# A graph network: unit matrix on VectorE, the usual path behind the branch, two tiles of A zeroed ahead, row groups of one tile at the end, and a shorter last half strip of A

### Which function is being tuned?

```python
edge_index = jnp.stack([src, dst])
x = _layernorm(x + _L0_gnn_ref(x, edge_index, edge_weight, ...))         # segment_sum(w * (x @ W)[dst], src) + b
x = _layernorm(x + _L1_gnn_ref(x, src, dst, edge_weight, ...))           # relu([x, segment_sum(w * x[dst], src)] @ W + b)
x = _layernorm(x + _L2_gnn_ref(x, src, dst, edge_weight, ...))           # (1+eps)*x + segment_sum(x), two dense + batch norm
x = _layernorm(x + _L3_gnn_ref(x, src, dst, ...))                        # three dense layers with segment_max over edges
```

### What was edited?

- `ident_b` is made on VectorE: a scan counts 1 to 128 along each row, a DMA lays the count of row 0 across the partitions, and a comparison writes the unit matrix. Before, GpSimd made a float32 unit matrix and ScalarE copied it.
- Two tiles of A are zeroed ahead of the loads of x and W0 instead of five. The fills for the list of layer 3 move from behind all tiles of A to behind W0.
- The flag is inverted, and the usual path on GpSimd is now the first branch of `If`.
- The row groups of layer 0 are 5, 5, 4, 4, 3, 2, 1, 1 tiles instead of 5, 5, 5, 5, 3, 2.
- In layers 1 and 2 the second half of the last strip has 248 columns instead of 320 (the nodes end at 3125).

```diff
@@ -25,6 +25,7 @@
 NG = NT // GT
 GC = GT * P
 PIECE = GC // 2
+LAST_PIECE = -(-(N - (NG - 1) * GC - PIECE) // 8) * 8
 SLOTS0 = 2 * GT
 
 BLOCKS, CB = 28, 14
@@ -36,7 +37,7 @@
 BACK = FAR - 1
 PADS_PER_NODE = 3
 
-GROUPS0 = [range(0, 5), range(5, 10), range(10, 15), range(15, 20), range(20, 23), range(23, NT)]
+GROUPS0 = [range(0, 5), range(5, 10), range(10, 14), range(14, 18), range(18, 21), range(21, 23), range(23, 24), range(24, NT)]
 
 AROUND = BACK + CB + BACK
 QUARTERS = 4
@@ -373,7 +375,8 @@
             eng.sem_inc(tick[name], 1)
 
         EARLY, LATE = range(2), range(2, GT)
-        AHEAD = GT
+
+        AHEAD = 2
         N_WEIGHT_LOADS = len(weights) - 1 + len(rows) + len(cols)
 
         Z = {"L1": 0, "prep": 1}
@@ -470,10 +473,14 @@
 
             sp.dma_start(dstH[:, :], halo(dst_flat, BACK + CH + FAR)).then_inc(halo_in, 16)
             sp.dma_start(srcH[:, :], halo(src_flat, BACK + CH)).then_inc(halo_in, 16)
+
+            sp.wait_ge(counted, 1)
+            sp.dma_start(own_no[:, :], count[0:1, :], allow_slow_non_contiguous=True
+                         ).then_inc(own_no_in, 16)
             sp.dma_start(dst_b[:, :, :], dst_blocks.rearrange("p (b e) -> p b e", b=BLOCKS)).then_inc(edges_in, 16)
             sp.dma_start(src_b[:, :, :], src_blocks.rearrange("p (b e) -> p b e", b=BLOCKS)).then_inc(edges_in, 16)
             sp.dma_start(w_b[:, :, :], w_blocks.rearrange("p (b e) -> p b e", b=BLOCKS)).then_inc(edges_in, 16)
-            sp.dma_start(eps1[:, :], eps.rearrange("(a b) -> a b", a=1).to_broadcast([P, 1])).then_inc(eps_in, 16)
+            sp.dma_start(eps1[:, :], eps.rearrange("(a b) -> a b", a=1).to_broadcast([P, 1])).then_inc(edges_in, 16)
 
             sp.wait_ge(zeros_ready, 1)
             sp.dma_start(A_rows[NP:NP + 1, :].rearrange("o (p c) -> (o p) c", p=P), AT[:, 0, 0:NT]).then_inc(a_zeroed[0], 16)
@@ -481,23 +488,22 @@
                 if t == AHEAD:
 
                     full = N // P
-                    sp.wait_ge(x_zero, 1)
+                    sp.wait_ge(fills_ready, 1)
                     sp.dma_start(XA[:, 0:full, :], x[0:full * P, :].rearrange("(t p) d -> p t d", p=P)).then_inc(x_in, 16)
                     sp.dma_start(XA[0:N - full * P, full, :], x[full * P:N, :]).then_inc(x_in, 16)
                     sp.dma_start(W0s[:, :, :], weights[0][1]).then_inc(w0_in, 16)
-                    for c in range(AHEAD // GT):
-                        sp.wait_ge(a_zeroed[c], 16 * (GT + (c == 0)))
+                    sp.wait_ge(fills_ready, 2)
+                    sp.dma_start(IL[0:CELLS, :].rearrange("(p c) o -> p (c o)", p=P), empty[:, :]).then_inc(il_zeroed, 16)
+                    sp.dma_start(IL[LIST0:LIST0 + CAP, :].rearrange("(p c) o -> p (c o)", p=P), pad_keys[:, :]).then_inc(il_zeroed, 16)
+                    for g, cell in enumerate((CELLS, LIST0 + CAP)):
+                        sp.dma_start(IL[cell:cell + 1, :], guards[0:1, g:g + 1]).then_inc(il_zeroed, 16)
+                    sp.wait_ge(a_zeroed[0], 16 * (AHEAD + 1))
                     sp.sem_inc(tiles_zero, AHEAD)
                 if t > AHEAD:
 
-                    sp.wait_ge(a_zeroed[(t - 1) // GT], 16 * ((t - 1) % GT + 1))
+                    sp.wait_ge(a_zeroed[(t - 1) // GT], 16 * ((t - 1) % GT + 1 + (t <= GT)))
                     sp.sem_inc(tiles_zero, 1)
                 sp.dma_start(A_rows[t * P:(t + 1) * P, :], AT[:, 0, :]).then_inc(a_zeroed[t // GT], 16)
-            sp.wait_ge(fills_ready, 1)
-            sp.dma_start(IL[0:CELLS, :].rearrange("(p c) o -> p (c o)", p=P), empty[:, :]).then_inc(il_zeroed, 16)
-            sp.dma_start(IL[LIST0:LIST0 + CAP, :].rearrange("(p c) o -> p (c o)", p=P), pad_keys[:, :]).then_inc(il_zeroed, 16)
-            for g, cell in enumerate((CELLS, LIST0 + CAP)):
-                sp.dma_start(IL[cell:cell + 1, :], guards[0:1, g:g + 1]).then_inc(il_zeroed, 16)
             for l in range(LAYERS3):
                 fill = AT[:, 0, 0:D].rearrange("p (h n) -> p h n", h=FH) if l < 2 else RT[:, :, 0:P]
                 sp.dma_start(S[l][NONE_ROW:NONE_ROW + P, :].rearrange("p (h n) -> p h n", h=FH), fill).then_inc(zero_row_in, 16)
@@ -627,7 +633,7 @@
                                pattern=[[-1, P]], channel_multiplier=1).then_inc(pool_const, 1)
             pool.affine_select(out=upto[:, :], in_=ones[:, :], compare_op=ALU.is_ge, fill=0.0, base=0,
                                pattern=[[1, P]], channel_multiplier=-1).then_inc(pool_const, 1)
-            pool.memset(XA[:, NT - 1, :], 0.0).then_inc(x_zero, 1)
+            pool.memset(XA[:, NT - 1, :], 0.0).then_inc(fills_ready, 1)
             pool.memset(eps_col[:, :], EPS)
             pool.memset(RT[:, :, :], -HUGE)
             pool.memset(empty[:, :], NOTHING)
@@ -648,7 +654,7 @@
             pool.partition_all_reduce(reach_all[:, :], reach[:, :], P, bass.bass_isa.ReduceOp.max).then_inc(reach_ready, 1)
 
             pool.wait_ge(flag_ready, 1)
-            serial = pool.value_load(reach_i[0:1, BLOCKS:BLOCKS + 1], min_val=0, max_val=1)
+            fast = pool.value_load(reach_i[0:1, BLOCKS:BLOCKS + 1], min_val=0, max_val=1)
 
             def scatter(t):
 
@@ -809,14 +815,7 @@
                 pool.wait_ge(scattered[b % S_TURNS], 16 * CB * (b // S_TURNS + 1))
                 pool.sem_inc(blocks_done, 1)
 
-            with pool.If(serial):
-                scatter_serially()
-                pool.sem_inc(blocks_done, BLOCKS)
-                take_list()
-                for l in range(LAYERS3):
-                    gather_list(l)
-                    pool_serially(l)
-            with pool.Else():
+            with pool.If(fast):
                 for b in range(BLOCKS):
                     zeroed(b)
                     for t in range(b * CB, (b + 1) * CB):
@@ -829,6 +828,13 @@
                 for l in range(LAYERS3):
                     gather_list(l)
                     list_ends(l)
+            with pool.Else():
+                scatter_serially()
+                pool.sem_inc(blocks_done, BLOCKS)
+                take_list()
+                for l in range(LAYERS3):
+                    gather_list(l)
+                    pool_serially(l)
 
         @block.vector
         def _(v):
@@ -847,6 +853,8 @@
 
 
 
+            v.wait_ge(pool_const, 1)
+            v.tensor_tensor_scan(count[:, :], ones[:, :], ones[:, :], 0.0, ALU.mult, ALU.add).then_inc(counted, 1)
             v.wait_ge(halo_in, 32)
             link(v.tensor_scalar(pool_lo[:, :], srcH[:, :], float(BY_TILE), None, ALU.mult))
             v.tensor_scalar(pool_hi[:, :], pool_lo[:, :], TILE_SHIFT + 1, None, ALU.logical_shift_right)
@@ -855,6 +863,9 @@
                                         op0=ALU.add, op1=ALU.max))
             link(v.scalar_tensor_tensor(out=pool_key[:, :], in0=dstH[:, 0:BACK + CH], scalar=float(NPOOL), in1=pool_of[:, :],
                                         op0=ALU.mult, op1=ALU.add))
+            v.wait_ge(counted, 1)
+            v.wait_ge(own_no_in, 16)
+            v.tensor_scalar(ident_b[:, :], count[:, :], own_no[:, 0:1], None, ALU.is_equal).then_inc(ident_ready, 1)
             piece = CH // QUARTERS
             for q in range(QUARTERS):
                 own = pool_key[:, BACK + q * piece:BACK + (q + 1) * piece]
@@ -869,7 +880,7 @@
             link(v.tensor_tensor(seg_a[:, :], dst_own, dstH[:, BACK + FAR:BACK + FAR + CH], ALU.is_ge))
             link(v.tensor_tensor(eq[:, :], eq[:, :], seg_a[:, :], ALU.max))
             v.tensor_reduce(col[:, 0:1], eq[:, :], AX.X, ALU.max)
-            v.wait_ge(edges_in, 16 * 3)
+            v.wait_ge(edges_in, 16 * 4)
 
             def by_block(X):
                 return X.rearrange("p (b e) -> p b e", b=BLOCKS)
@@ -903,7 +914,7 @@
             v.wait_ge(reach_ready, 1)
             link(v.tensor_scalar(reach[0:1, 0:BLOCKS], reach_all[0:1, 0:BLOCKS], 1.0, 1.0, ALU.mult, ALU.add))
             v.tensor_copy(reach_i[:, 0:BLOCKS], reach[0:1, 0:BLOCKS])
-            v.tensor_copy(reach_i[:, BLOCKS:BLOCKS + 1], reach_all[0:1, BLOCKS:BLOCKS + 1]).then_inc(flag_ready, 1)
+            v.tensor_scalar(reach_i[:, BLOCKS:BLOCKS + 1], reach_all[0:1, BLOCKS:BLOCKS + 1], -1.0, 1.0, ALU.mult, ALU.add).then_inc(flag_ready, 1)
 
             for g, ks in enumerate(GROUPS0):
                 last = v.tensor_scalar(need[:, g, :], reach_all[0:1, BLOCKS + 1:], -float(ks[-1]), None, ALU.is_ge)
@@ -961,7 +972,6 @@
             v.tensor_scalar(neg_other[:, :], neg_other[:, :], float(-SRC), None, ALU.add)
             for b in range(2, BLOCKS):
                 rank(b)
-            v.wait_ge(eps_in, 16)
             link(v.tensor_scalar(eps1[:, :], eps1[:, :], 1.0, None, ALU.add))
 
             def take_list():
@@ -1487,8 +1497,6 @@
                 last.then_inc(r_ready, 1)
 
 
-            act.wait_ge(pool_const, 2)
-            act.activation(ident_b[:, :], ident[:, :], ACT.Copy).then_inc(ident_ready, 1)
             act.wait_ge(quarter_summed, QUARTERS)
             for t in range(NT):
```

(18 more changed lines are left out.)

### Where does the old version spend its time?

One profiled execution on the slowest core, in us unless ns is written; L12 is line 12 of the kernel. 1 busy time (PEld: TensorE's weight loads), 2 busy tenths in 40 slices (PEclk: granted clock), 3 DMA queues, 4 the chain that ended last, 5 costly groups with the idle time before them and its releaser, 6 DMA issues. The chain is left out here.

```text
span 2323.9 us, 30180 instructions
## 1 busy us (share of the span) xinstructions
PE 1826.9 (79%) x9970; PEld 1385.6 (60%) x9970; DVE 1367.8 (59%) x2502; ACT 580.7 (25%) x1196; POOL 1302.5 (56%) x1300
## 2 busy tenths in 40 slices
PE   3329465499789998899977778878999898898894
PEld 3218354388789997888865545435765346564363
DVE  7992010012744555533355367999378996579995
ACT  0100000000354453455544423222311002211015
POOL 2777777777776777777100135672545723456631
PEclk8759687799899999999988889999999999999997
DMA  8774213134355553555531356896567853667722
GB/s 339 304 281 148 85 57 114 49 122 142 103 159 145 146 147 98 138 146 141 149 115 32 115 207 251 286 326 231 180 213 248 274 199 103 203 224 264 267 63 71
DMA packets 173342, 400.01 MB, mean 172 GB/s; under 512 B 46165, under 2 KB 80006, under 8 KB 169750
## 3 DMA queue, kind: packets, MB, share of 16 engines
q1 hardware_dynamic: 124358, 333.20, 42.9%
q0 software_dynamic: 48848, 65.06, 9.9%
HBM read 268.92 MB, written 129.21 MB: 171 GB/s over the span
## 5 line engine op out<-in xcount | busy, mean ns | idle before, releaser
L1889 PE MATMUL bank<-o_ring,h_parts 126*128 126x392 bf16 x3600 | 653.8, 333 | 87.0 <-DVE XA L1265 53.0
L742 POOL DMA_INDIRECT rings<-pool_in,list_src x408 | 405.9, 995 | 423.3 <-DVE rings L1277 208.1
L1889 PEld LDWEIGHTS bank<-o_ring,h_parts 126*128 126x128 bf16 x3600 | 339.4, 98 | 378.5 <-DVE XA L1265 125.2
L716 POOL DMA_INDIRECT places_and_list<-il_val,il_idx x392 | 429.2, 1095 | 135.8 <-issue 133.0
L1265 DVE TENSOR_TENSOR XA<-bank,XA 128x784 f32<-128x784 f32 x456 | 435.5, 966 | 64.2 <-PE bank L1889 63.8
L657 POOL DMA_INDIRECT adjacency<-total,place_i x392 | 377.4, 963 | 131.8 <-issue 117.6
L1042 DVE TENSOR_TENSOR lo_ring<-a_ring,hi_ring 128x640 fp32r<-128x640 f32 x250 | 204.3, 826 | 265.7 <-ACT x_hi_ring L1468 261.0
L1749 PE MATMUL bank<-hi_ring,x_hi_ring 128*128 128x320 f32 x1000 | 234.2, 316 | 26.8 <-DVE lo_ring L1042 18.2
L1462 ACT ACTIVATE hi_ring<-a_ring 128x640 fp32r<-128x640 f32 x250 | 184.3, 737 | 228.9 <-DMA a_ring<-adjacency 199.7
L1751 PE MATMUL bank<-lo_ring,x_hi_ring 128*128 128x320 f32 x1000 | 231.7, 313 | 0.0
L1753 PE MATMUL bank<-hi_ring,x_lo 128*128 128x320 f32 x1000 | 231.2, 313 | 0.0
(11 more groups left out here) (273 smaller groups left out, 1910.8 us busy)
## 6 DMA issues: line engine op xcount, KB each, us to landing
a_ring<-adjacency SPq DMA_DIRECT2D x315, 320.0 KB
running_max<-rings SPq DMA_DIRECT2D x102, 512.0 KB, 3.8
adjacency<-AT SPq DMA_DIRECT2D x25, 1600.0 KB, 5.5
o_ring<-picks SPq DMA_DIRECT2D x50, 784.0 KB, 6.3
o_ring<-places SPq DMA_DIRECT2D x25, 784.0 KB, 7.6
picks<-o_ring SPq DMA_DIRECT2D x25, 784.0 KB, 6.0
a_ring_b<-adjacency SPq DMA_DIRECT2D x60, 320.0 KB, 4.9
h_rows<-pool_in SPq DMA_DIRECT2D x75, 125.0 KB
```

The costliest lines, as they stand in the source:

```text
L716: pool.indirect_dma_start(out=IL, out_offset=bass.IndirectOffsetOnAxis(ap=il_idx[:, t:t + 1], axis=0), in_=il_val[:, t:t + 1], in_offset=N ...
L742: pool.indirect_dma_start(out=g_ring[:, u, :], out_offset=None, in_=H[l], in_offset=bass.IndirectOffsetOnAxis(ap=list_src[:, t:t + 1], axis=0)
L1889: last = pe.matmul(out[o], h_parts[0:ROWS, m % H_SLOTS, part, f * P:(f + 1) * P], o_ring[0:ROWS, m % O_SLOTS, cols[o]], start=part == 0 an ...
```

### What were the times without the change?

| | |
|---|---|
| time, median of 3 runs | 2328.08 us (2322.1 to 2329.49) |
| time of the profiled execution | 2325.77 us |
| its span | 2323.9 us |
| granted TensorE clock, mean | 0.91 |
| TensorE busy | 1826.9 us (79%) |
| VectorE busy | 1367.8 us (59%) |
| GpSimd busy | 1302.5 us (56%) |
| ScalarE busy | 580.7 us (25%) |

### What happened to the run time?

The kernel now needs 0.88% less time.

The changed kernel takes 2308.15 us (median of 8 runs, 2300.44 to 2312.82) against 2327.56 us for the kernel before (8 runs). The ratio is 0.9912, 95% interval 0.9897 to 0.9927: 19.4 us in the medians, faster by 0.9%. The profiled execution took 2310.31 us with a span of 2308.8 us and a mean clock of 0.909, 15.1 us less than the span before.

A forecast was written before the change was run, and what follows sets the result against it. Until about 575 us a relay of VectorE, GpSimd and TensorE was taken to bound the kernel, then TensorE in two later aggregations. Savings of 10 + 2.3 + 8.5, about 21 us, gave 2307 us, between 2297 and 2319.

The forecast's parts named there:

- the start: Start of the relay up to the first scatter: earlier counting and a shorter gap before scattering, together 10 us.
- the two other terms: End of the scatter, 2.3 us, and fewer columns in the two later aggregations, 8.5 us.
- The unit matrix: Relay start: VectorE makes the matrix earlier, so its third comparison can start near 13 us, 7 to 8 us sooner.
- The gap between the first places and the first scatter: GpSimd begins scattering 5.7 us after the first places; some is the far branch, 2 to 3 us should go.
- The zeroing order: Relay start: the A tiles zeroed ahead and the edge loads should be in time; no size given.
- The row groups: End of the scatter: TensorE does 16 tile strips instead of 17, at 2.32 us each, saving 2.3 us.
- That tiles 23 and 24 gain nothing from being apart: End of the scatter: both tiles need the last block, so splitting them brings nothing more.
- The shorter half strip: Two later aggregations: 72 columns cut from 150 matmuls per layer, 21,600 columns, 9 to 10 us, counted as 8.5.
- The reserve for weight loads: Two later aggregations: only 8.5 of 9 to 10 us counted, since weight loads may not shrink with the columns.
- The way to slower: Later zeroing holds back early scatters and short strips stall on loads and added sums: 2337 us; slower given 0.04.

### Why was the prediction right, and where its terms were off?

The forecast was 2307 us, from 21 us less; measured are 2308.15 us, 19.4 us less. The main cause is the earlier start of the scatter: its first instruction comes at 39.0 instead of 50.7 us and its last at 534.1 instead of 546.2 us, 12.1 us of the 19.4. That the sum came so close is luck in part: the start was put too low (10 us) and the two other terms too high, and the errors cancelled.

- **The unit matrix, forecast at 7 to 8 us of the 10 us at the start: held, a little less.** VectorE had waited 9.24 us for the first count, whose matmuls waited for the unit matrix until 17.16 us. With the matrix made on VectorE the wait is 1.57 us, the third comparison starts 7.5 us sooner, and the first places (the cells to which GpSimd scatters) stand 6.3 us sooner. With the matrix alone given back to GpSimd and ScalarE the first scatter came 6.6 us later, the last 7.0 and layer 1 6.3 us later.
- **The gap between the first places and the first scatter, forecast to shrink by 2 to 3 us through the branch: it shrank by 5.4 us, from 5.7 to 0.3.** This term was too small. With the serial path alone put first again in the changed kernel the gap was 2.8 us, so there the branch is worth 2.5 us, as forecast. In the kernel before it cost more. The DMA queue that carries instructions moved two packets of 8 KB 3.6 and 4.3 us behind the write of the flag that chooses GpSimd's path, and a third 9.5 us behind it (at 48.5 us), and the first scatter began 2.1 us behind the third, at 50.66 us. In the changed kernel with the old branch order the third packet came 6.9 us behind the flag, and the first scatter again 2.1 us behind it. With the usual path first there is one such packet, ahead of the places. So all of the 5.7 us in the kernel before lay behind this fetch; the signal that the first tiles are zero was given by 41.0 us, ahead of the places at 45.0. The trace does not name the engine that a packet is for, and why the fetch took 2.6 us longer in the kernel before was not isolated; five tiles of zeros instead of two stood in the DMA queue there. The Trainium skill, "Runtime: NRT & Kernel Launch", section "Instruction fetch mechanics", says that a taken branch to code outside the fetched pages stops the engine until the target has been brought in by DMA. The packets, and the gap that comes and goes with the branch order, agree with it.
- **The zeroing order, forecast as only "in time": it is a condition of the gain.** The prediction gave it no term. With five tiles of A ahead of x again, and all else as changed, the signal that the tiles are zero comes at 43.0 us, 4.7 us behind the first places; the first scatter is 4.9 us later, the last 8.3 us, layer 1 7.7 us. What the unit matrix, the branch order and the zeroing order cost at the last scatter when each is undone alone (7.0, 1.8 and 8.3 us) is 17.1 us in sum, more than the 12.1 of all together, because the start waits for the latest of places, code and zero tiles. The new place of the fills for the list of layer 3 was not tested alone.
- **The row groups, forecast at 2.3 us by 16 strips instead of 17: about 1 us.** With the old groups back, the first final sum came 27.4 us behind the last scatter, with the new ones 26.5 us. The count of strips was right. The 2.32 us for each was a mean over the whole stretch with its slow start; at full clock a strip takes 2.16 us. And the new groups leave TensorE idle for 18.16 us ahead of the last tiles: it then ran its first 20 matmuls in 7.60 us at a granted clock of 0.62, where the same number takes 4.3 us at full clock. The old groups, behind 3.41 us of idle time, lost 1.8 us in their first 30 matmuls, so 1.5 of the 2.16 us went into the slower start. That tiles 23 and 24 gain nothing from being apart was said; this was not tested alone.
- **The shorter half strip, forecast at 8.5 us: 5.6 us (2.8 to 8.6), measured with this edit alone on the kernel before.** The direction and the count of columns were right and the size off, the largest miss of the sum. By time alone 8.5 us lies at the very end of the interval; the lengths of the two last strips in eight traces decide for less, 5.8 us. Each pair of matmuls starts 33 ns sooner (0.26 us instead of 0.293), and 300 pairs would give 9.9 us. The reserve for weight loads was put in the wrong place: 72 columns fewer save at 2.2 columns per ns, as before. What was left out is the supply of prepared A. In the last strip of layer 1 VectorE works for 3.7 us on the layer norm of the strip before and is late with the low part of a tile; TensorE, now faster, waits 3.2 to 3.6 us in this strip instead of 1.3 to 1.9. In three of the six kernels with the cut six or seven pairs behind that wait run at the lower clock, 0.48 us each instead of 0.26, and their strips are 1.7 us longer than those of the other three (45.0 to 45.2 against 43.3 to 43.5 us). So layer 1 gives 2 us (46.3 to 44.2 us for its last strip, means of two and six kernels). Layer 2 gives 3.8 us (44.4 to 40.5 us): 4.6 us in three kernels, less in the three that have a slow spell or a wait of 1.49 us in this strip. Why the clock falls in some executions and not in others was not isolated. The Trainium skill, "TensorE: Matmul & The Clock Gate", section "Back-to-back issue gap", gives for isolated matmuls at full clock an interval of the columns over 2.4 GHz and 2.5 ns. By it 72 columns are 30 ns, an estimate near the 33 ns per pair, and 320 columns 135.8 ns, 11 ns under the 146.5 ns measured here.
- **The way to slower, zeroing behind x and stalls of short strips: did not come.** The zeroing of the later tiles held nothing back for long (two waits, 0.6 us in all), and strips of one tile follow each other every 2.16 us with VectorE's sum of 1.49 us inside.

The terms as measured: 12.1 us at the last scatter, 1.8 us from there to the first final sum (1 of them by the groups), 5.6 us in the last strips, 19.5 us in sum against 19.4 us. They come from single traces and from medians that spread by some 5 us, so the agreement to 0.1 us says little. The profiled execution itself is 15.1 us shorter than the one before: from the first to the last strip of layer 2, where nothing was changed, it takes 242.1 us against 237.9, and the other kernels with the change take 237.8 to 242.4 us there.

### What carries over to other kernels?

At the start of a relay, list everything that the first instruction waits for, with its time: data, code behind a branch, and the signal of a buffer. Taking one away brings only the distance to the next, and an experiment that puts one back says what it costs now, not what share of the gain it had.

When work is cut from the engine that sets the pace, look how far its feeders are ahead. Here 11% of the columns of one strip were cut, 4.9 us, and in layer 1 more than half of that was given back: some 1.9 us in longer waits for a feeder that was busy with other work, and 1.7 us more in three of six kernels, where the clock was lower behind the wait.

### What was not expected of the hardware?

- Idle time just ahead of work on the critical path can cost clock. After 18.16 us without work TensorE's granted clock was 0.62 in the next 9 us, and 20 matmuls took 7.60 instead of 4.3 us; after 3.41 us idle it was 0.82 in the next 8.5 us. In the middle of a strip it is not certain: after waits of 2.41, 2.54 and 2.60 us three kernels ran six or seven pairs of matmuls at 0.48 instead of 0.26 us, and after waits of 2.52, 2.55 and 2.62 us three others stayed at full clock, as the kernel before did after 1.28 us.
- A far branch on GpSimd left 9.1 to 12.4 us between the write of its flag and the first instruction behind it, in three kernels, with three packets of 8 KB in the instruction queue meanwhile. Most of that was hidden here, since the data came 6.0 to 6.3 us after the flag.
- The issue of one DMA can hold its engine for long: the load of x took SyncE 18.4 to 20.2 us to issue with five tiles of zeros (8 MB) in front of it, in three kernels, and 7.3 to 11.0 us with two, in five. What stands behind it in program order, here the signal that the tiles are zero, waits as long.
- GpSimd's first `affine_select` starts late: 11.3 to 12.5 us after the engine had done its fills, with nothing in the trace that it waits for. This is why the bfloat16 unit matrix stood only at 17.1 us in the kernel before; made by a scan, a DMA and a comparison on VectorE it stood at 7.1 us.
